# K and V projections of a first batch by weight halves, at the start of a cross-attention and FFN kernel

## The chip, the cores and the metric

The kernel runs on one core of a Trainium2 chip. The metric is the device time of one execution in microseconds; each figure is a median of several runs.

## The reference

```python
def _L0_xattn_ref(hidden_states, cross_attention_states, ...):   # 32 heads, 8 KV heads of 128
    q, k, v = (x @ wq.T), (ctx @ wk.T), (ctx @ wv.T)             # split by heads
    q, k = rmsnorm(q, q_norm_w), rmsnorm(repeat(k), k_norm_w)    # over the 128 of a head
    scores = q @ k.T / sqrt(128) + mask
    return softmax(scores) @ repeat(v) @ wo.T
x = x + _L0_xattn_ref(_layernorm(x), ctx_4096, mask, ...)        # x 2x256x512, ctx 2x512x512
x = x + _L0_ffn_ref(_layernorm(x), weight, bias, centroids, assignments)
```

The FFN is a dense 512x512 product that is kept only for the rows and columns which a softmax over 64 centroids selects. It lies at the end, far from the change.

## The kernel before

Every operand of a matmul is split into a high and a low f16 part, and a product is three matmuls (high·high, high·low, low·high). A projection of 128 context rows to 512 columns is thus 4 chunks of the 512 inputs x 3 passes = 12 matmuls (`project`). A *turn* is four 128x128 f32 transposes on TensorE.

The context has T = 8 tiles of 128 rows, TB = 4 in each of two batches. The K and V weights come in two halves of 512 columns (4 heads each). Each tile needs four projections, `k_proj(t, half)` and `v_proj(t, half)`. What follows a K projection: ScalarE squares it (`k_square`), VectorE sums the squares (`k_sum`), GpSimd makes the inverse root (`inv_rms`, two small instructions), VectorE scales the rows (`k_norm`), TensorE turns them (`k_turn`), ScalarE and VectorE write the high and low parts of kT (`k_part`, `k_low`). After a V projection come only `v_part` and `v_low`.

The order of each engine's instructions is written out by hand, and the engines meet at semaphores. SyncE issues the loads in one queue: tile 0, `wk` half 0 (four pieces of 256 KB), the two norm weights of 0.5 KB, `wv` half 0, `wk` half 1, tile 1, `wv` half 1, tiles 2 and 3, x, and then `wq`, the second batch and the rest, each behind a wait. A weight piece gets its high part from GpSimd (`w_high`) and its low part from VectorE (`w_low`, line 847, in the helper of line 843); a context tile gets its high part from ScalarE (`split_ctx`) and its low part from VectorE (`ctx_low`).

TensorE starts with tile 0 alone:

```python
            k_proj(0, 0)
            v_proj(0, 0)
            k_proj(0, 1)
            k_turn(0, 0)
            v_proj(0, 1)
```

then a loop does tiles 1 to 4, both halves of each, with one x row block per tile: layer norm, `x_turn`, and one piece of `wq` cast for the first Q projections. Tiles 5 to 7 are written out, among them the first three Q projections; then come eight groups of heads, four units of 128 queries each, with scores, softmax, PV and output projection, and the next group's Q projection and weight casts between them. The first group's softmax starts with little ahead of it; from the second on the work of units overlaps.

K projections write the banks `S[0]` and `S[1]`, K turns `S[2]` and `S[3]` (`TR`); V projections `PV` and `OP`.

## Time and profile before

| | |
|---|---|
| median of 3 runs | 471.98 us (471.68 to 472.13) |
| the profiled execution | 472.36 us |
| its span | 470.5 us |
| TensorE busy | 446.2 us, 95% |
| VectorE busy | 397.8 us, 85% |
| ScalarE busy | 284.8 us, 61% |
| GpSimd busy | 254.5 us, 54% |

The span is what the trace covers; 1.86 us of the execution lie outside it. Busy time is an average over stages: the start, the projections, the groups and the FFN each have their own limit. PE is TensorE, PEld its weight loads, DVE VectorE, ACT ScalarE, POOL GpSimd and SP SyncE. A row of the timeline merges instructions of one kind; a start is that of the first.

### The profile page before, as it was taken

How to read it: one execution, taken by the hardware profiler on the slowest of the kernel's cores; microseconds unless marked ns; L12 is line 12 of the kernel's file. 1: busy time of each engine (PE TensorE's matmuls, PEld its weight loads, DVE VectorE, ACT ScalarE, POOL GpSimd, SP SyncE). 2: the span in 40 equal slices, each digit the busy share in tenths (PEclk: the TensorE clock that was granted, in tenths of full speed). 3: DMA queues.
4: the chain of work that ended last, by engine and by line, in shares of the span. 5: the costliest groups of instructions: out<-in, count | busy, mean ns of one | idle time of the engine just before them, and what ended most of it. 6: DMA issues, size and time to landing. Idle time of an engine off the chain costs nothing.

```text
span 470.5 us, 8546 instructions
## 1 busy us (share of the span) xinstructions
PE 446.2 (95%) x2129; PEld 205.9 (44%) x2129; DVE 397.8 (85%) x842; ACT 284.8 (61%) x690; POOL 254.5 (54%) x326
## 2 busy tenths in 40 slices
PE   4799999999969999999999999999999999997994
PEld 1255555554424444444444444444444444443441
DVE  5976665578987989999999899999989999998686
ACT  2244443366676677777777777767777776774320
POOL 6733333346665666666566666665666666563200
PEclk9999999999979999999999999999999999999998
DMA  7962002004999999999989999888889897676602
GB/s 246 375 183 89 0 1 89 2 0 102 176 178 150 176 173 195 167 176 176 183 175 176 188 173 169 179 178 180 178 172 187 172 175 138 131 128 118 95 1 91
DMA packets 180520, 68.73 MB, mean 146 GB/s; under 512 B 167632, under 2 KB 167760, under 8 KB 180368
## 3 DMA queue, kind: packets, MB, share of 16 engines
q1 hardware_dynamic: 180496, 68.45, 70.8%
q8 instruction: 10, 0.16, 0.1%
q14 instruction: 14, 0.11, 0.1%
HBM read 26.22 MB, written 1.05 MB: 58 GB/s over the span
## 4 chain that ended last, share of the span: by engine, by line
PE 81%; DVE 8%; issue 4%; POOL 3%; ACT 2%; DMA 1%; DVEq 0%; SPq 0%; POOLq 0%
PE o_proj L481 17%; PE pv L464 16%; PE scores L448 15%; PE q_turn L434 7%; PE scores L332 7%; PE q_proj L434 7%; PE o_proj L332 3%; PE pv L332 3%; DVE w_parts L843 2%; PE scores L573 2%; PE q_proj L332 2%; DVE stage L1029 1%; POOL stage L1278 1%; PE scores L338 1%; DMA stage<-in_wk 1%
## 5 line engine op out<-in xcount | busy, mean ns | idle before, releaser
L1278 POOL TENSOR_SCALAR stage<-ring,inv_total 128x512 f16<-128x512 f32 x128 | 96.5, 754 | 118.9 <-DVE inv_total L1016 118.6
L738 ACT ACTIVATE ring<-ring,neg_max 128x512 f32<-128x512 f32 x128 | 92.3, 721 | 79.1 <-DVE neg_max L1023 79.1
L1029 DVE SCALAR_TENSOR_TENSOR stage<-ring,inv_wide,stage 128x512 f16<-128x512 f32 x128 | 125.8, 983 | 2.7 <-POOL stage L1278 2.6
L448 PE MATMUL scores<-kT,qT 128*128 (+1 forms) x384 | 104.3, 381 | 2.0 <-DMA qT<-stage 2.0
L1023 DVE CUSTOM_DVE_ANT_0 ring<-scores,mask 128x512 f32<-128x512 f32 x128 | 87.3, 682 | 20.2 <-PE scores L448 20.1
L464 PE MATMUL pv<-ctx_mem,vals 128*128 128x512 f16 x384 | 95.3, 386 | 1.8 <-DVE stage L843 1.7
L481 PE MATMUL o_proj<-w_parts,stage 128*128 128x512 f16 x384 | 92.3, 379 | 2.9 <-DVE stage L843 1.9
L1223 POOL TENSOR_TENSOR w_parts<-stage,w_parts 128x512 f16<-128x512 f32 (+1 forms) x68 | 79.2, 1166 | 6.0 <-issue 0.9
L464 PEld LDWEIGHTS pv<-ctx_mem,vals 128*128 (+1 forms) x384 | 37.9, 99 | 48.9 <-issue 5.5
L481 PEld LDWEIGHTS o_proj<-w_parts,stage 128*128 128x128 f16 x384 | 37.2, 98 | 49.0 <-DVE stage L843 2.9
L448 PEld LDWEIGHTS scores<-kT,qT 128*128 128x128 f16 x384 | 37.6, 98 | 47.6 <-DMA qT<-stage 2.5
L1238 POOL TENSOR_TENSOR rms<-ss_eps,neg_half 128x4 f32<-128x4 f32 x48 | 49.6, 1032 | 4.0
L859 DVE TENSOR_REDUCE ss<-squares 128x4 f32<-128x512 f32 x45 | 30.1, 669 | 16.5 <-ACT squares L624 16.3
L434 PE MATMUL q_proj<-w_parts,xT 128*128 128x512 f16 x180 | 43.7, 379 | 0.0
L332 PE MATMUL scores<-w_parts,ctx_mem 128*128 128x512 f16 x144 | 34.7, 391 | 8.1 <-DVE w_parts L843 8.1
L640 ACT ACTIVATE stage<-stage 128x512 f32<-128x512 f32 (+1 forms) x68 | 41.5, 616 | 0.0
L645 ACT CAST w_parts<-stage 128x512 f16<-128x512 f32 (+1 forms) x68 | 41.1, 605 | 0.0
L434 PE MATMUL q_turn<-w_parts,xT 128*128 128x512 f16 x168 | 40.8, 379 | 0.0
L744 ACT ACTIVATE inv_wide<-inv_total 128x1 f32<-128x1 f32 x128 | 25.9, 202 | 20.3 <-DVE inv_total L1016 19.9
L1235 POOL TENSOR_SCALAR ss_eps<-ss 128x4 f32<-128x4 f32 x48 | 9.6, 199 | 51.8 <-DVE ss L859 44.2
L624 ACT ACTIVATE squares<-scores 128x512 f32<-128x512 f32 x16 | 9.6, 597 | 31.8 <-PE scores L332 31.8
L434 PEld LDWEIGHTS q_proj<-w_parts,xT 128*128 128x128 f16 x180 | 17.6, 98 | 21.0
(106 smaller groups left out, 510.8 us busy)
## 6 DMA issues: line engine op xcount, KB each, us to landing
stage<-in_wq SPq DMA_DIRECT2D x36, 256.0 KB, 3.8
stage<-in_wo SPq DMA_DIRECT2D x32, 256.0 KB, 3.9
stage<-in_wk SPq DMA_DIRECT2D x8, 256.0 KB, 5.8
ctx_mem<-stage SPq DMA_TRANSPOSE x128, 3.2
stage<-in_wv SPq DMA_DIRECT2D x4, 256.0 KB, 5.1
ring<-in_wv SPq DMA_DIRECT2D x4, 256.0 KB, 6.4
acc<-in_x SPq DMA_DIRECT2D x1, 1024.0 KB, 9.4
stage<-in_ctx SPq DMA_DIRECT2D x1, 1024.0 KB, 5.2
```

The costliest lines, as they stand in the source:

```text
L332: last = nc.tensor.matmul(out, lhs(a, c), w[:, b, c], start=(c == 0 and n == 0), stop=(c == C - 1 and n == 2))
L434: last = nc.tensor.matmul(Q_BANK[(tt + 1) % 2][:], xT[:, a, c, tt * P:(tt + 1) * P], w_parts[:, q_slot[parity], b, c], start=(c == 0 and n ...
L448: last = nc.tensor.matmul(S[h][:], qT[:, tt, a, h * P:(h + 1) * P], kT[:, s, b * TB:(b + 1) * TB, ds(g, 1), :].rearrange("p t o k -> p t ( ...
L464: last = nc.tensor.matmul(PV[:], vals[:, a, b * TB + k, ds(g, 1), :].rearrange("p o d -> p (o d)"), pT[:, tt % 2, s, k], start=(k == 0 and ...
L481: last = nc.tensor.matmul(OP[:], attnT[:, tt % 2, a, h * P:(h + 1) * P], w_parts[:, o_slot[parity], s, h], start=(h == 0 and n == 0), stop ...
L640: nc.scalar.activation(at, at, ACT.Copy, scale=W_SCALE).then_inc(scaled_sem, 1)
L738: nc.scalar.activation(ring[:, h], ring[:, h], ACT.Exp, bias=neg_max[:, h:h + 1], scale=-1.0, accum_out=total[:, h:h + 1]).then_inc(exp_re ...
L1023: nc.vector.tensor_tensor_reduce(ring[:, h], S[h][:], mask[:, tt % QB], 1.0 / S_SCALE, BIG, ALU.add, ALU.min, neg_max[:, h:h + 1]).then_in ...
L1029: nc.vector.scalar_tensor_tensor(probs[:, h, LO], ring[:, h], inv_wide[:, h:h + 1], probs[:, h, HI], ALU.mult, ALU.subtract).then_inc(p_lo, 1)
L1223: nc.gpsimd.tensor_tensor(at(LO), stage[:, src, ds(k * N, N)], at(HI), ALU.subtract).then_inc(lo_sem, 1)
L1238: nc.gpsimd.tensor_tensor(rms[:, side], ss_eps[:, side], neg_half[:], ALU.pow).then_inc(rms_sem, 1)
L1278: nc.gpsimd.tensor_scalar(probs[:, h, HI], ring[:, h], inv_total[:, h:h + 1], P_SCALE, ALU.mult, ALU.mult).then_inc(p_hi, 1)
```

## The change

The loads of tiles 1 to 3 go right behind the first `wk` block, one tile per transfer. TensorE does 20 transposes of the identity ahead of its first projection. Then it projects the first batch's four tiles with half 0 of `wk` and of `wv` before any half 1: K of tiles 0 to 2, the turn of tile 0, K of tile 3, and then V projections and K turns in alternation. The half 1 pass follows, with the layer norm, `x_turn` and `wq` cast of one x row block in each of its four steps. Tile 4 comes after it with both halves.

The eight casts of `wk` and `wv` half 0 move from GpSimd to ScalarE (`first_high`). GpSimd keeps those of half 1, between the inverse roots. VectorE's list is reordered to match, and the second batch's tiles are cast from the third step on, two tiles ahead of the loop of before. A new index `place(t, half)` counts K and V projections in the new order; all helpers use it for semaphores and buffers. K uses four banks in rotation and is turned in the bank of its own projection, so `k_proj` n waits for `k_low` of n - 4, and a turn no longer waits for the `k_low` before it; the first V projections use four banks. The loops of this stage are unrolled on all engines.

```diff
-        TR = S[2:4]
...
-        FIRST_CTX = ((0, 1), (1, 2), (2, TB))
+        FIRST_CTX = tuple((k, k + 1) for k in range(TB))
...
+        def place(t, half):
+            return TB * half + t if t < TB else HALVES * t + half
+        def v_bank(n):
+            return (PV, OP, QP, QTB)[n] if n < TB else V_BANK[n % 2]
...
             load_weights(stage[:, WK0], wk_d[0], wk_loaded[0])
+            for n in range(1, TB):
+                load_ctx(n)
             sp.dma_start(qk_w[:, 0:1], qw_d).then_inc(norm_w_loaded, 16)
             sp.dma_start(qk_w[:, 1:2], kw_d).then_inc(norm_w_loaded, 16)
             load_weights(stage[:, WV0], wv_d[0], wv_loaded[0])
             load_weights(stage[:, WK1], wk_d[1], wk_loaded[1])
-            load_ctx(1)
             load_weights(ring_block, wv_d[1], wv_loaded[1])
-            load_ctx(2)
...
             def k_proj(t, half):
-                n = HALVES * t + half
-                if past(n, 2):
-                    pe.wait_ge(k_normed, n - 1)
-                project(S[half][:], ctx_cols(t), w_parts[:, wk_sl[half]],
-                        wk_lo[half] if isinstance(t, int) else None).then_inc(k_proj_done, 1)
+                n = place(t, half)
+                if n >= 4:
+                    pe.wait_ge(k_lo, n - 3)
+                project(S[n % 4][:], ctx_cols(t), w_parts[:, wk_sl[half]],
+                        wk_lo[half] if t == 0 else None).then_inc(k_proj_done, 1)
 
             def v_proj(t, half):
-                n = HALVES * t + half
-                if past(n, 2):
+                n = place(t, half)
+                if n >= TB:
                     pe.wait_ge(v_lo, n - 1)
-                project(V_BANK[half][:], ctx_cols(t), w_parts[:, wv_sl[half]],
-                        wv_lo[half] if isinstance(t, int) else None).then_inc(v_proj_done, 1)
+                project(v_bank(n)[:], ctx_cols(t), w_parts[:, wv_sl[half]],
+                        wv_lo[half] if t == 0 else None).then_inc(v_proj_done, 1)
 
             def k_turn(t, half):
-                n = HALVES * t + half
+                n = place(t, half)
                 pe.wait_ge(k_normed, n + 1)
-                if past(n, 2):
-                    pe.wait_ge(k_lo, n)
-                turn(TR[half], normed[:, half]).then_inc(kT_done, 1)
+                turn(S[n % 4], normed[:, n % 2]).then_inc(kT_done, 1)
...
+            for _ in range(WARM):
+                nc.tensor.transpose(QP[:, 0:P], ident[:], ident[:])
+            for t in range(3):
+                pe.wait_ge(ctx_lo, t + 1)
+                k_proj(t, 0)
+            k_turn(0, 0)
+            pe.wait_ge(ctx_lo, TB)
+            k_proj(3, 0)
             v_proj(0, 0)
-            k_proj(0, 1)
-            k_turn(0, 0)
-            v_proj(0, 1)
+            k_turn(1, 0)
+            v_proj(1, 0)
+            k_turn(2, 0)
+            v_proj(2, 0)
+            k_turn(3, 0)
+            v_proj(3, 0)
...
-            def tile_and_x(t):
-                pe.wait_ge(ctx_lo, t + 1)
-                k_proj(t, 0)
-                k_turn(t - 1, 1)
-                v_proj(t, 0)
+            for t in range(TB):
                 k_proj(t, 1)
-                k_turn(t, 0)
-                x_turn(t - 1)
+                if t >= 1:
+                    k_turn(t - 1, 1)
+                    x_turn(t - 1)
                 v_proj(t, 1)
-            with pe.Fori(1, LN_TILES) as t:
-                tile_and_x(t)
+
+            pe.wait_ge(ctx_lo, TB + 1)
+            k_proj(TB, 0)
+            k_turn(TB - 1, 1)
+            x_turn(TB - 1)
+            v_proj(TB, 0)
+            k_proj(TB, 1)
+            k_turn(TB, 0)
+            v_proj(TB, 1)
...
-                elif h < 2:
-                    pe.wait_ge(k_normed, NK - 1 + h)
                 else:
                     pe.wait_ge(k_lo, NK - 3 + h)
...
+            def first_high(slot, src, loaded, hi_sem, c):
+                act.wait_ge(loaded[c], 16)
+                nc.scalar.activation(w_parts[:, slot, HI, c], stage[:, src, c * N:(c + 1) * N], ACT.Copy,
+                                     scale=W_SCALE).then_inc(hi_sem, 1)
             act.wait_ge(ctx_loaded[0], 16)
             split_ctx(0, 0)
-            k_square(0, 0)
-            act.wait_ge(ctx_loaded[1], 16)
-            split_ctx(1, 1)
-            v_part(0, 0)
-            k_square(0, 1)
+            for c in range(C):
+                first_high(wk_sl[0], WK0, wk_loaded[0], wk_hi[0], c)
+            for t in range(1, TB):
+                act.wait_ge(ctx_loaded[t], 16)
+                split_ctx(t, t)
+                if t == 1:
+                    k_square(0, 0)
+            k_square(1, 0)
+            first_high(wv_sl[0], WV0, wv_loaded[0], wv_hi[0], 0)
+            first_high(wv_sl[0], WV0, wv_loaded[0], wv_hi[0], 1)
+            k_square(2, 0)
             act.wait_ge(qk_w_ready, 1)
             k_part(0, 0)
-            act.wait_ge(ctx_loaded[2], 16)
-            for k in range(2, TB):
-                split_ctx(k, k)
-            v_part(0, 1)
+            first_high(wv_sl[0], WV0, wv_loaded[0], wv_hi[0], 2)
+            first_high(wv_sl[0], WV0, wv_loaded[0], wv_hi[0], 3)
+            k_square(3, 0)
+            v_part(0, 0)
+            k_part(1, 0)
+            v_part(1, 0)
+            k_part(2, 0)
+            v_part(2, 0)
+            k_part(3, 0)
+            v_part(3, 0)
...
+            for t in range(TB):
                 k_square(t, 1)
-                k_part(t, 0)
-                x_part(t - 1, QTB, xT_done, t)
-                act.wait_ge(ctx1_loaded, 16)
-                split_ctx(t + TB - 1, t - 1)
-                w_high(q_slot[0], WQ_STAGE, t - 1, wq_hi, wq_scaled, t)
+                if t == 0:
+                    for k in range(C):
+                        act.wait_ge(wq_loaded[k], 16)
+                else:
+                    k_part(t - 1, 1)
+                    x_part(t - 1, QTB, xT_done, t)
+                w_scale(WQ_STAGE, t, wq_scaled)
                 v_part(t, 1)
-
-            with act.Fori(1, LN_TILES - 2) as t:
-                tile_and_x(t)
-            for t in range(LN_TILES - 2, LN_TILES):
-                tile_and_x(t)
+                w_high(q_slot[0], WQ_STAGE, t, wq_hi, wq_scaled, t + 1)
+                if t >= 2:
+                    act.wait_ge(ctx1_loaded, 16)
+                    split_ctx(TB + t - 2, t - 2)
+            k_square(TB, 0)
+            k_part(TB - 1, 1)
+            x_part(TB - 1, QTB, xT_done, TB)
+            v_part(TB, 0)
+            k_square(TB, 1)
+            k_part(TB, 0)
+            split_ctx(TB + 2, 2)
+            v_part(TB, 1)
+            split_ctx(TB + 3, 3)
...
             ctx_low(0, 0)
             for c in range(C):
                 w_low(wk_sl[0], stage[:, WK0], c, wk_hi[0], wk_lo[0])
-            for c in range(C):
-                w_low(wv_sl[0], stage[:, WV0], c, wv_hi[0], wv_lo[0])
+            ctx_low(1, 1)
+            ctx_low(2, 2)
+            k_sum(0, 0)
+            ctx_low(3, 3)
             dve.wait_ge(norm_w_loaded, 32)
             nc.vector.tensor_tensor(qk_w[:, 2:3], qk_w[:, 0:1], qk_w[:, 1:2], ALU.mult).then_inc(qk_w_step, 1)
             dve.wait_ge(qk_w_step, 1)
             nc.vector.tensor_scalar(qk_w[:, 3:4], qk_w[:, 2:3], -K_SCALE, None, ALU.mult).then_inc(qk_w_ready, 1)
             dve.wait_ge(qk_w_ready, 1)
-            k_sum(0, 0)
-            for c in range(C):
+            k_sum(1, 0)
+            def v0_low(c):
+                w_low(wv_sl[0], stage[:, WV0], c, wv_hi[0], wv_lo[0])
+            def k1_low(c):
                 w_low(wk_sl[1], stage[:, WK1], c, wk_hi[1], wk_lo[1])
-            ctx_low(1, 1)
+            def v1_low(c):
+                w_low(wv_sl[1], ring_block, c, wv_hi[1], wv_lo[1])
             k_norm(0, 0)
+            v0_low(0)
+            v0_low(1)
+            k_norm(1, 0)
+            k_sum(2, 0)
+            v0_low(2)
+            v0_low(3)
+            k_low(0, 0)
+            k_norm(2, 0)
+            k1_low(0)
+            k_sum(3, 0)
+            k1_low(1)
             v_low(0, 0)
-            for c in range(C):
-                w_low(wv_sl[1], ring_block, c, wv_hi[1], wv_lo[1])
-            k_sum(0, 1)
-            k_low(0, 0)
-            ctx_low(2, 2)
-            k_norm(0, 1)
-            v_low(0, 1)
-            ctx_low(3, 3)
+            k_norm(3, 0)
+            k_low(1, 0)
+            k1_low(2)
+            v_low(1, 0)
+            k1_low(3)
+            k_low(2, 0)
+            v1_low(0)
+            v1_low(1)
+            v_low(2, 0)
+            k_low(3, 0)
+            v1_low(2)
+            v1_low(3)
+            v_low(3, 0)
...
+            for t in range(TB):
+                k_sum(t, 1)
+                nc.vector.bn_stats(ln_stats[:, 0], acc[:, t]).then_inc(ln_step, 1)
+                if t >= 1:
+                    k_low(t - 1, 1)
+                dve.wait_ge(ln_step, 2 * t + 1)
                 nc.vector.bn_aggr(ln_mv[:, 0], ln_stats[:, 0]).then_inc(ln_step, 1)
+                k_norm(t, 1)
+                dve.wait_ge(ln_step, 2 * t + 2)
                 nc.vector.tensor_scalar(ln_var[:, 0:1], ln_mv[:, 0, 1:2], EPS, X_SCALE ** -2,
                                         ALU.add, ALU.mult).then_inc(ln_var_ready, 1)
+                if t >= 1:
+                    x_low(t - 1, QTB, t)
+                v_low(t, 1)
+                dve.wait_ge(ln_rstd_ready, t + 1)
+                nc.vector.tensor_scalar(ring[:, 0], acc[:, t], ln_mv[:, 0, 0:1], ln_rstd[:, 0:1],
                                         ALU.subtract, ALU.mult).then_inc(xn_ready, 1)
+                if t >= 2:
+                    ctx_low(TB + t - 2, t - 2)
+            k_sum(TB, 0)
+            k_low(TB - 1, 1)
+            k_norm(TB, 0)
+            x_low(TB - 1, QTB, TB)
+            v_low(TB, 0)
+            k_sum(TB, 1)
+            k_low(TB, 0)
+            k_norm(TB, 1)
+            ctx_low(TB + 2, 2)
+            v_low(TB, 1)
+            ctx_low(TB + 3, 3)
...
+            def k_inv_rms(n):
+                inv_rms(n % 2, k_ss, k_eps, k_rms, n)
+            k_inv_rms(0)
+            k_inv_rms(1)
+            w_high(wk_sl[1], stage[:, WK1], wk_loaded[1], wk_hi[1], 0)
+            k_inv_rms(2)
+            w_high(wk_sl[1], stage[:, WK1], wk_loaded[1], wk_hi[1], 1)
+            k_inv_rms(3)
+            for c in range(2, C):
                 w_high(wk_sl[1], stage[:, WK1], wk_loaded[1], wk_hi[1], c)
             for c in range(C):
                 w_high(wv_sl[1], ring_block, wv_loaded[1], wv_hi[1], c)
+            for t in range(TB):
+                k_inv_rms(TB + t)
+                pool.wait_ge(ln_var_ready, t + 1)
                 nc.gpsimd.tensor_tensor(ln_rstd[:, 0:1], ln_var[:, 0:1], neg_half[:, 0:1],
                                         ALU.pow).then_inc(ln_rstd_ready, 1)
+                w_low(q_slot[0], WQ_STAGE, t, wq_hi, t + 1, wq_lo)
+            k_inv_rms(HALVES * TB)
+            k_inv_rms(HALVES * TB + 1)
```

Left out: the same use of `place` in the helpers of ScalarE and VectorE, and, in the last two pieces, the removed lines.

## Rows read from the trace of the kernel before

**Rows 1.** The page: the span and the busy time of each engine.
```profile
span 470.5 us, 8546 instructions
...
PE 446.2 (95%) x2129; PEld 205.9 (44%) x2129; DVE 397.8 (85%) x842; ACT 284.8 (61%) x690; POOL 254.5 (54%) x326
```

**Rows 2.** The chain of waits, 0 to 140: start us, us, what, instructions.
```profile
7.06 7.17 DVE w_parts L843 x7
...
24.23 2.59 PE scores L332 x12
...
70.91 2.59 PE scores L332 x12
...
93.38 0.44 PE scores L338 x4
...
96.84 2.60 PE q_proj L332 x12
...
136.99 4.00 PE pv L464 x9
```

**Rows 3.** Stretches: us, busy of each engine (instructions), clock, DMA share, GB/s.
```profile
0.00:24.00 24.00, 13.60 (x52) 4.67 (x53) 18.25 (x25) 5.94 (x9) 15.94 (x28) 1.00 0.88 306
41.52:53.19 11.67, 11.67 (x61) 6.05 (x60) 8.06 (x15) 5.60 (x10) 4.12 (x6) 1.00 0.00 0
```

**Rows 4.** Timeline, 4 to 18: start us, us, engine, line, operation [idle before].
```profile
4.00 0.63 ACT L617 ACTIVATE ctx_mem<-stage 128x512 f16<-128x512 f32 x1 [1.98 <-DMA stage<-in_ctx]
...
4.81 1.02 POOL L1216 TENSOR_SCALAR w_parts<-stage 128x512 f16<-128x512 f32 x1 [3.17 <-DMA stage<-in_wk]
...
5.86 0.69 DVE L843 SCALAR_TENSOR_TENSOR w_parts<-stage,w_parts 128x512 f16<-128x512 f32 x1 [0.51 <-POOL w_parts L1216]
...
6.70 1.44 PE L332 MATMUL scores<-w_parts,ctx_mem 128*128 128x512 f16 x3 [6.70 <-DVE w_parts L843]
...
14.16 0.56 DVE L895 TENSOR_TENSOR qk_w<-qk_w 128x1 f32<-128x1 f32 x1
...
15.42 0.63 ACT L617 ACTIVATE ctx_mem<-stage 128x512 f16<-128x512 f32 x1 [3.66 <-DMA stage<-in_ctx]
...
17.54 0.68 DVE L843 SCALAR_TENSOR_TENSOR w_parts<-stage,w_parts 128x512 f16<-128x512 f32 x1
```

**Rows 5.** One weight load each, fourth of wk, first of wv: issue, landing.
```profile
L245 SPq DMA_DIRECT2D stage<-in_wk x1: 432/432/432, 2.6 to 2.6; - x1
...
DMA to landing us min/median/max: 4.8/4.8/4.8
...
L245 SPq DMA_DIRECT2D stage<-in_wv x1: 432/432/432, 4.0 to 4.0; - x1
...
DMA to landing us min/median/max: 4.9/4.9/4.9
```

**Rows 6.** Groups, 42 to 53.66: busy us, mean ns of one | idle before.
```profile
L863 DVE TENSOR_TENSOR normed<-scores,rms 128x512 f32<-128x512 f32 x3 | 2.1, 691 | 1.1 <-POOL rms L1238 1.1
L1238 POOL TENSOR_TENSOR rms<-ss_eps,neg_half 128x4 f32<-128x4 f32 x2 | 2.0, 1008 | 0.2
L859 DVE TENSOR_REDUCE ss<-squares 128x4 f32<-128x512 f32 x2 | 1.4, 686 | 2.5 <-ACT squares L624 2.5
...
L843 DVE SCALAR_TENSOR_TENSOR kT<-scores,qk_w,kT 128x512 f16<-128x512 f32 x1 | 0.7, 734 | 0.0
...
L843 DVE SCALAR_TENSOR_TENSOR vals<-o_proj,vals 128x512 f32 x1 | 0.7, 677 | 0.0
```

**Rows 7.** Timeline, 35 to 37, GpSimd and VectorE.
```profile
35.52 1.15 POOL L1223 TENSOR_TENSOR w_parts<-stage,w_parts  x1 [0.25 <-issue]
...
36.51 0.72 DVE L843 SCALAR_TENSOR_TENSOR ctx_mem<-stage,ctx_mem  x1
```

**Rows 8.** DMA, 0 to 24 and 24 to 36: last load's landing; code packets, MB, share.
```profile
ring<-in_wv SPq DMA_DIRECT2D x4, 256.0 KB, 6.4
...
q8 instruction: 1, 0.02, 0.7%
```

More of the change, by code:

```diff
@@ L26 @@
 BIG = 3.0e38
+WARM = 20
 X_SCALE = 2.0 ** 6
@@ L620, in k_square @@
             def k_square(t, half):
[L621 to L624 removed]
+                n = place(t, half)
+                act.wait_ge(k_proj_done, n + 1)
+                if n >= 2:
+                    act.wait_ge(k_ss, n - 1)
+                nc.scalar.activation(squares[:, n % 2], S[n % 4][:], ACT.Square).then_inc(k_sq, 1)
             def k_part(t, half):
[L627 removed]
+                n = place(t, half)
+                act.wait_ge(kT_done, n + 1)
                 nc.scalar.activation(kT[:, HI, ds(t, 1), half * GH:(half + 1) * GH].rearrange("p o g k -> p (o g k)"),
[L629 removed]
+                                     S[n % 4][:], ACT.Copy, scale=qk_w[:, 3:4]).then_inc(k_hi, 1)
             def v_part(t, half):
[L632 removed]
+                n = place(t, half)
+                act.wait_ge(v_proj_done, n + 1)
                 nc.scalar.activation(vals[:, HI, ds(t, 1), half * GH:(half + 1) * GH].rearrange("p o g d -> p (o g d)"),
[L634 removed]
+                                     v_bank(n)[:], ACT.Copy,
                                      scale=V_SCALE / (C_SCALE * W_SCALE)).then_inc(v_hi, 1)
@@ L923, in _ @@
             dve.wait_ge(x_loaded, 16)
-            def tile_and_x(t):
-                tt = t - 1
-                k_sum(t, 0)
-                nc.vector.bn_stats(ln_stats[:, 0], row(acc, tt)).then_inc(ln_step, 1)
-                k_low(t - 1, 1)
-                counted = held(dve, 2 * t - 1)
-                dve.wait_ge(x_loaded, 16)
-                dve.wait_ge(ln_step, counted)
+            for t in range(TB):
[4 more added lines that the diff above has]
+                dve.wait_ge(ln_step, 2 * t + 1)
@@ L932, in tile_and_x @@
                 nc.vector.bn_aggr(ln_mv[:, 0], ln_stats[:, 0]).then_inc(ln_step, 1)
-                k_norm(t, 0)
-                dve.wait_ge(ln_step, 2 * t)
+                k_norm(t, 1)
+                dve.wait_ge(ln_step, 2 * t + 2)
                 nc.vector.tensor_scalar(ln_var[:, 0:1], ln_mv[:, 0, 1:2], EPS, X_SCALE ** -2,
                                         ALU.add, ALU.mult).then_inc(ln_var_ready, 1)
-                v_low(t, 0)
-                dve.wait_ge(ln_rstd_ready, t)
-                nc.vector.tensor_scalar(ring[:, 0], row(acc, tt), ln_mv[:, 0, 0:1], ln_rstd[:, 0:1],
-                                        ALU.subtract, ALU.mult).then_inc(xn_ready, 1)
@@ L941, in tile_and_x @@
-                k_sum(t, 1)
-                k_low(t, 0)
-                k_norm(t, 1)
-                x_low(tt, QTB, t)
-                ctx_low(t + TB - 1, t - 1)
-                v_low(t, 1)
-            with dve.Fori(1, LN_TILES - 2) as t:
-                tile_and_x(t)
-            for t in range(LN_TILES - 2, LN_TILES):
-                tile_and_x(t)
+                if t >= 1:
+                    x_low(t - 1, QTB, t)
+                v_low(t, 1)
+                dve.wait_ge(ln_rstd_ready, t + 1)
```

49 lines of the change are left out of this document (11 added, 38 removed).

## The prediction

> **What bounds the kernel now.** I read the page first. The span is 470.5 us; the profiled execution took 472.36, so 1.86 lie around the span, and its time is 0.38 above the 471.98 median of the three runs. TensorE is busy 95% of the span [rows 1], so the question is where the other 5% is.
>
> The chain of waits answers that [rows 2]. Before 24.23 its longest piece is seven of VectorE's low parts in 7.17 us. From 24.23, where `k_proj(1, 0)` starts, to 70.91, where `k_proj(5, 0)` starts, there are 46.68 us, and the work in between is 16 projections at 2.59 and 12 turns at 0.44, together 46.72: no gap. By 70.91 TensorE has done 20 projections and 13 turns, 57.5 us of work, so 13.4 us are lost, all of them before 24.23. The stretches say the same: in 0 to 24 TensorE is busy 13.60 us [rows 3], and a part of that runs slowly (below).
>
> Two causes show in the first instructions [rows 4]. Only tile 0 is there: ScalarE gets tile 1 at 15.42, after a wait on its transfer, and until then TensorE has four projections to do. Their weight pieces come 1.02 us apart (7.17 us for seven), where three matmuls at full pace take 0.65 (2.59 / 4). VectorE alone takes 0.68 for a low part; beside GpSimd's casts one takes 1.02 or so. The first three matmuls take 1.44, about 0.43 each against 0.216 later: the pace of the lower clock level (1.2 against 2.4 GHz), though the clock column reads 1.00.
>
> Behind 70.91 nothing is fixed in time. TensorE's pieces go on to the `q_proj` at 96.84, which releases the softmax chain of the first group, and that ends in the `pv` of 136.99 [rows 2]. If `k_proj(5, 0)` starts earlier, all of it moves as one piece. So I look for one number: when `k_proj(5, 0)` starts in the changed kernel, with the same 20 projections and 13 turns ahead of it.
>
> **The change part by part.**
>
> **Loads.** SyncE issues tiles 1 to 3 right behind the first weight block. The fourth `wk` piece lands at 2.6 + 4.8 = 7.4, and the transfer that now has the next place lands at 4.0 + 4.9 = 8.9 [rows 5], with two tiny loads ahead of it that go behind the tiles. So tile 1 lands at 8.9 at the latest; at the earliest 0.7 behind the last `wk` piece (256 KB at the 0.7 us spacing of the later pieces, an estimate), 8.1. Tiles 2 and 3 follow by about 10.5. The other weight blocks come some 2.4 us later than before, but their use moves back by much more: the V half 0 is first used at about 18.
>
> **First projection.** ScalarE does the eight casts of `wk` and `wv` half 0 in place of GpSimd; I cost one at its cast of a context tile, 0.63, same shape and types [rows 4]. Piece 0 is there at about 4.75: cast to 5.4, low part to 6.1, and 0.15 later (6.55 to 6.70 in rows 4) TensorE starts at 6.25. Piece 3: 7.4, cast to 8.1, low part to 8.8, matmuls 8.95 to 9.6. GpSimd is idle there, so the low parts run at 0.68.
>
> **Second and third.** Tile 1: 8.1 to 8.9, split 0.63, low part 0.69, 0.15: `k_proj(1, 0)` starts at 9.65 to 10.45. Tile 2's split is queued on ScalarE behind the square of tile 0 (9.75 to 10.35), so it is split by 11.0 and its low part done at 11.7, before `k_proj(2, 0)` can start (12.25 to 13.05) and no stall.
>
> **First turn.** `k_turn(0, 0)` can start when `k_proj(2, 0)` ends, 14.85 to 15.65, and needs `k_norm(0, 0)`. VectorE's order from 11.7: `k_sum(0, 0)` to 12.3, `ctx_low(3)` to 12.9, the two `qk_w` steps (0.78 from 14.16 to the next instruction at 14.94; first of them in rows 4) to 13.7, `k_sum(1, 0)`, whose square ends at 12.95 to 13.85, to 14.5, `k_norm(0, 0)` to 15.0 or 15.2. So the turn starts between 15.1 and 15.65. I take 15.4.
>
> **From there to `k_proj(5, 0)`.** 17 projections and 13 turns, 44.03 + 5.72 = 49.75, if TensorE never waits: 65.15. I checked each wait. `v_proj(0, 0)` at 18.4 needs four low parts; ScalarE casts pieces 2 and 3 behind `k_part(0, 0)` by 18.0, VectorE's low parts end at 18.3 and 18.9, and are wanted at 19.7 and 20.4. Later turns wait for a norm, which follows its projection by a square 0.6, a sum 0.69, GpSimd's two steps 1.2 and a norm 0.69, 3.5 us with the hops [rows 6]; one V projection and other work lie between. `v_proj(0, 1)` at 32.7 needs the last low part of `wv` half 1, about 31.3; this is the smallest margin, 1.4 us. GpSimd's casts of the second halves, 8 of them, run from 16 to 27, over VectorE's list; I counted the slower 1.02 for the low parts they meet.
>
> **Second half.** Layer norm, x turn and Q cast of a tile now have one iteration of 2 projections and 2 turns, 6.06 us, where they had 11.67. VectorE is busy 8.06 us in an iteration of before [rows 3]; less one sum, one norm, one `k_low`, one `v_low` (0.69 + 0.69 + 0.73 + 0.68) [rows 6] that is 5.3, 87% of 6.06. From an iteration's start its list runs: square 3.4, sum 4.1, statistics 4.7, `k_low` 5.4, norm 6.3 (after GpSimd's 1.2), `x_low` 7.1, `v_low` 7.7, x row 8.3; TensorE turns that row at 6.06 + 2.59 + 0.44 = 9.1, 0.8 of margin. It holds if VectorE isn't slowed.
>
> **At nothing.** Banks turned in place, the wait for `k_lo` three projections back (long done), the first scores' wait (the same PE order ahead of them), the second batch's tiles cast earlier, the unrolled loops: TensorE's own queue covers them. Without this cover each is worth a projection's wait, at most 2.59.
>
> **The 20 warm transposes.** They run from 1.5, before any data is there. At 0.11 each (0.44 for four) they end at 3.7, at the half pace at 5.9: before 6.25, so free. If neither the load nor the pace overlapped as it does in a turn (0.21, twice that at the lower level), they would end at 10.1: `k_turn(0, 0)` at about 17.9, 2.5 us lost. I take free, since a turn, four such transposes, takes 0.44 in the chain [rows 2].
>
> Whether they raise the clock no row shows. The Trainium skill (TensorE: Matmul & The Clock Gate, Part 4) says that transposes don't count as work for the clock. By that rule the first projection would begin at the lower level as before, the first turn would come at 16.1 (rival B) and the sum would lose 0.7; no run here shows which holds.
>
> **Sum.** 70.91 - 65.15 = 5.8 off the span: 464.7, with the 1.86 around it 466.6 against this execution's 472.36, and against the median 466.2.
>
> **Rivals.**
>
> A, the sum above: with the first turn at 15.1 to 15.65 the gain is 6.1 to 5.5, so 465.9 to 466.5, and 0.25 more on either side for the spread of the runs (471.68 to 472.13).
>
> B, a slow first projection: the matmuls at 0.43 from 6.25. Then piece 2 ends at 10.2, piece 3 at 10.9, the first turn comes at 16.1 and the time is 466.9. For: before, this projection started at 0.43 a matmul. Against: TensorE has now had over 2 us of instructions ahead of it. The clock-gate page's rule named above is this rival.
>
> C, VectorE becomes the bound of the second half. For: 5.3 of 6.06 is close, and beside GpSimd's casts a low part grew by 0.4. One such growth on three of its ops that touch SBUF alone is 6.5 an iteration, 0.4 over, 1.6 to 2 in four: 468. It ends slower than before if the growth is over 1.45 more than the slack of 0.76 in each iteration, that is from six of its eight wide ops on: at all eight 2.5 x 4 = 10, 476. Against: the GpSimd work here is `w_low`, and beside one of before VectorE's `ctx_low` takes 0.72 [rows 7].
>
> D, code: the unrolled loops are new instructions to fetch, and early fetches share a full queue, where a 256 KB load takes 6.4 us to land [rows 8]. One fetch that isn't ahead eats the gain (472.4), two make it slower (479). Against: one 0.02 MB fetch in 24 to 36 with no TensorE gap there [rows 8]. The Trainium skill (Runtime: NRT & Kernel Launch, Instruction fetch mechanics) says straight code is fetched ahead and taken branches are what stalls; the gapless loop of before doesn't show such a stall.
>
> E, the shift is given back in the first group: 472. For: a transfer or ScalarE's Q work could be late there. Against: all its loads are issued earlier than before.
>
> F, the transposes end at 10.1, as worked out above: 468.7. Nothing in the trace speaks for it.
>
> **The numbers.** A 0.58, B 0.19, C 0.09 (0.02 of it slower), D 0.06 (0.03 same, 0.03 slower), E 0.03, F 0.05. About 0.2%, 0.9 us, is what a measurement of this kernel can tell from no change. Faster 0.89, same 0.06, slower 0.05. The time is A's, 466.2. The range goes from 465.3 (A's lower end, and the turn at 14.85 should its norm be early) to 468.6, which takes in B and the mild C and leaves out F, D, E and the rest of C, under 0.2.
>
> **What would show it.** `k_proj(5, 0)` at 65.15 and the first `pv` of the long chain at 131.2; first projection from 6.25; three matmuls in 0.8 (B: 1.44); no wait of TensorE after 16. A wait at `x_turn` or `k_turn` in 33 to 54 is C; an idle TensorE with nothing named as releaser is D; an early `k_proj(5, 0)` with `pv` still near 137 is E. The sum is wrong if tile 1 lands much after 8.9 or the small norm weights, now behind the tiles, land after 13.

## The result, and the profile after

The changed kernel takes 466.51 us (median of 4 runs, 465.45 to 467.02), the kernel before beside it 471.83 (470.35 to 472.13): a ratio of 0.9884, 95% interval 0.9867 to 0.9902, faster by 1.2%. The forecast was 466.2, with 465.3 to 468.6 as its range. The profiled execution took 466.94; its span is 465.1 against 470.5 [rows 1], 5.4 less.

First the chain of waits of the changed kernel (start us, us, what, instructions), which answers to [rows 2]:

```profile
2.60 5.62 DMA stage<-in_wk
8.90 0.70 DVE w_parts L885
9.65 6.00 PE scores L340 x27
...
37.33 1.38 DVE ring L1008
38.76 0.66 PE q_turn L346 x4
...
65.78 2.59 PE scores L340 x12
...
91.71 2.60 PE q_proj L340 x12
...
131.86 4.00 PE pv L481 x9
```

The seven low parts on VectorE are gone from it. It now begins with the fourth `wk` piece in flight, one cast and one low part, and from 9.65 on it is TensorE. `k_proj(5, 0)` starts at 65.78 and not 70.91, 5.13 earlier; `q_proj` and the first `pv` move by the same 5.13. Nothing of the shift is lost between 65.78 and 131.86.

Two stretches, the same as in [rows 3] (us, busy of PE, PEld, DVE, ACT, POOL with instructions, clock, DMA share, GB/s):

```profile
0.00:24.00 24.00, 20.38 (x100) 11.04 (x101) 15.28 (x26) 12.38 (x20) 8.76 (x20) 1.00 0.93 321
41.52:53.19 11.67, 11.67 (x64) 6.32 (x62) 10.63 (x19) 7.09 (x13) 5.55 (x8) 1.00 0.00 1
```

TensorE is busy 20.38 of the first 24 us against 13.60, though part of that is the 20 transposes. In the second stretch it still has no gap, and VectorE went from 8.06 to 10.63 of 11.67: 5.5 in a step of 6.06, where the prediction had 5.3.

The start on the timeline (start us, us, engine, line, operation, tiles, count, idle before):

```profile
1.53 3.75 PE L379 MATMUL q_proj<-ident 128*128 128x128 f32 x20 [1.53 <-POOL ident L1282]
...
6.40 0.81 PE L340 MATMUL scores<-w_parts,ctx_mem 128*128 128x512 f16 x3 [1.12 <-DVE w_parts L885]
...
8.23 0.63 ACT L671 ACTIVATE w_parts<-stage 128x512 f16<-128x512 f32 x1 [0.50 <-DMA stage<-in_wk]
...
8.90 0.69 DVE L885 SCALAR_TENSOR_TENSOR w_parts<-stage,w_parts 128x512 f16<-128x512 f32 x1 [0.44 <-ACT w_parts L671]
...
15.49 0.66 PE L346 MATMUL scores<-ident,normed 128*128 128x128 f32 x4
```

The first three matmuls take 0.81, not the 1.44 of [rows 4]: full pace. Piece 4 landed at 2.6 + 5.6 = 8.2, the cast and the low part follow without a pause, and its matmuls start at 9.65. (The first turn starts at 15.49 here and, with the ends of matmuls made free of overlap, at 15.65 in the chain; the sums below take the chain.)

Then the one wait of the second half, at the first `x_turn`: the timeline of 37 to 39.5.

```profile
37.26 1.16 POOL L1294 TENSOR_TENSOR w_parts<-stage,w_parts 128x512 f16<-128x512 f32 x1
37.33 1.37 DVE L1008 TENSOR_SCALAR ring<-acc,ln_mv,ln_rstd 128x512 f32<-128x512 f32 x1
...
38.75 0.42 PEld L346 LDWEIGHTS q_turn<-ident,ring 128*128 128x128 f32 x4 [0.38 <-DVE ring L1008]
```

The x row takes 1.37, and GpSimd's low part lies beside nearly all of it. TensorE's weight load waits 0.38 for it. The list of TensorE's waits does not name this one, since the matmul that follows has no idle time of its own; the chain and the row of the weight load do.

Laid out as four terms, the profiled execution is: first turn at 15.65 (forecast 15.4), 50.13 from there to `k_proj(5, 0)` (49.75), 66.08 on to the first `pv` (66.08 before), and 333.24 to the end of the span (333.5 before). The span came out 0.4 over the forecast of 464.7, as +0.25 +0.38 -0.26. The last term is nothing that the prediction reckoned with: the same end of the span takes 332.2 to 333.5 in most profiles below and 330.7 in two. Each experiment below is read by the same four terms.

### The profile page after: what moved, and what is told of

It is laid out like the page before. It is cut to its first block, busy times and chain, and to the rows that moved or that the text cites. A ratio compares the mean times of both kernels' runs of the same rounds, so it can differ in the third digit from the quotient of the medians.

```text
span 465.1 us, 8420 instructions
## 1 busy us (share of the span) xinstructions
PE 447.5 (96%) x2149; PEld 209.6 (45%) x2149; DVE 397.3 (85%) x842; ACT 289.7 (62%) x698; POOL 247.4 (53%) x318
## 4 chain that ended last, share of the span: by engine, by line
PE 82%; DVE 6%; issue 4%; POOL 3%; ACT 2%; DMA 1%; SPq 0%; DVEq 0%; POOLq 0%
PE o_proj L498 17%; PE pv L481 16%; PE scores L465 15%; PE q_turn L453 7%; PE scores L340 7%; PE q_proj L453 7%; PE o_proj L340 3%; PE q_proj L340 2%; PE pv L340 2%; PE scores L590 2%; POOL stage L1353 1%; DVE stage L1100 1%; DMA stage<-in_wk 1%; PE scores L346 1%; PE q_turn L346 1%
## 5 line engine op out<-in xcount | busy, mean ns | idle before, releaser
L1294 POOL TENSOR_TENSOR w_parts<-stage,w_parts 128x512 f16<-128x512 f32 x68 | 79.2, 1165 | 6.7 <-ACT w_parts L665 1.6
L660 ACT ACTIVATE stage<-stage 128x512 f32<-128x512 f32 x68 | 41.6, 616 | 0.0
L665 ACT CAST w_parts<-stage 128x512 f16<-128x512 f32 x68 | 41.0, 604 | 0.0
L340 PE MATMUL scores<-w_parts,ctx_mem 128*128 128x512 f16 x144 | 33.1, 379 | 2.1 <-DVE w_parts L885 2.1
L453 PEld LDWEIGHTS q_proj<-w_parts,xT 128*128 128x128 f16 x180 | 17.6, 98 | 21.0
L1087 DVE RECIPROCAL inv_total<-total 128x1 f32<-128x1 f32 x128 | 19.9, 155 | 6.7 <-ACT ring L780 6.5
```

The costliest lines, as they stand in the source:

```text
L340: last = nc.tensor.matmul(out, lhs(a, c), w[:, b, c], start=(c == 0 and n == 0), stop=(c == C - 1 and n == 2))
L453: last = nc.tensor.matmul(Q_BANK[(tt + 1) % 2][:], xT[:, a, c, tt * P:(tt + 1) * P], w_parts[:, q_slot[parity], b, c], start=(c == 0 and n ...
L660: nc.scalar.activation(at, at, ACT.Copy, scale=W_SCALE).then_inc(scaled_sem, 1)
L1294: nc.gpsimd.tensor_tensor(at(LO), stage[:, src, ds(k * N, N)], at(HI), ALU.subtract).then_inc(lo_sem, 1)
```

## The experiments

Each kernel was timed, in 5 to 12 runs, beside the kernel before, and each ratio is to those runs of before. The first four experiments ran together, then the next four, then the last three; ratios compare across these groups better than medians.

**The changed kernel again.** No edit.

> The changed kernel as it is, timed beside the three others on one chip. Theory: the sum holds, 5.1 to 5.8 us less than the kernel before, ratio 0.988 to 0.989. Rival: the first measurement caught a lucky phase, and the ratio is nearer 0.991 (4 us).

466.74 (465.08 to 467.46), ratio 0.9898 [0.9875, 0.9921]. The kernel is faster again, by 4.7 between the medians, less than the expected 5.1 to 5.8; the interval takes in both the theory and the rival. The spread, 2.4 us, is wider than that of the first four runs, and the profile shows where a part of it may come from (timeline, TensorE):

```profile
1.53 4.53 PE L379 MATMUL q_proj<-ident 128*128 128x128 f32 x20 [1.53 <-POOL ident L1282]
7.84 9.22 PE L340 MATMUL scores<-w_parts,ctx_mem 128*128 128x512 f16 x36 [1.78 <-DVE w_parts L885]
```

Here the first `wk` piece landed later, TensorE idled 1.78 after its transposes, and the 36 matmuls of the first three projections took 9.22 where 36 at 0.216 take 7.8. The first turn came at 17.07 and not at 15.65. The stage of 50.13 and the 66.10 behind it are unchanged.

**No transposes ahead.**

```diff
-WARM = 20
+WARM = 0
```

> The changed kernel without the 20 transposes ahead of the first projection. Theory: the transposes raise the clock. Without them the first three matmuls take 1.44 us instead of 0.81 and the half pace lasts some 3.4 us from 6.4, so the first projection ends at 10.7 to 11.1 instead of 10.3 and the time is 0.3 to 0.8 longer than the changed kernel's. Rival, from the rule that transposes don't count as work for the clock: the first three matmuls take 0.81 without them too, and the time is the same within 0.2.

467.37 (466.06 to 468.96), ratio 0.9922 [0.9897, 0.9947]; first turn at 16.88.

```profile
6.45 10.43 PE L340 MATMUL scores<-w_parts,ctx_mem 128*128 128x512 f16 x36 [6.45 <-DVE w_parts L885]
```

The same 36 matmuls take 10.43 from an early start at 6.45: the slow first pace of [rows 4] is back, so the transposes are what took it away. In the time, the difference to the kernel with them is 0.6 (467.37 against 466.74). That is of the size expected, but it lies inside the spread of both, so the times do not show it.

**The casts back on GpSimd.**

```diff
-            for c in range(C):
-                first_high(wk_sl[0], WK0, wk_loaded[0], wk_hi[0], c)
...
+            for c in range(C):
+                w_high(wk_sl[0], stage[:, WK0], wk_loaded[0], wk_hi[0], c)
```

(and the same for the four pieces of `wv`.)

> The changed kernel with the eight casts of the first halves back on GpSimd, the V ones between the first inverse roots. Theory: a cast there takes 1.0 instead of 0.63 and meets VectorE's low parts, so the last piece of the first projection is 0.5 later and the kernel 0.5 to 1.5 slower than the changed one. Rival: the loads set the pace of the first projection, TensorE waits for them anyway, and the time is within 0.2 of the changed kernel's.

467.02 (466.62 to 468.19), ratio 0.9916 [0.9897, 0.9935]: 0.3 from the changed kernel, which neither shows the expected 0.5 to 1.5 nor rules it out. The first turn came at 17.72, 2.07 later than in the changed kernel's profile, but the rows show that most of this is not the casts (timeline of TensorE, then the stretch of 8 to 12 as in [rows 3]):

```profile
7.23 0.81 PE L340 MATMUL scores<-w_parts,ctx_mem 128*128 128x512 f16 x3 [1.41 <-DVE w_parts L879]
8.74 8.98 PE L340 MATMUL scores<-w_parts,ctx_mem 128*128 128x512 f16 x33 [0.70 <-DVE w_parts L879]
...
8.00:12.00 4.00, 3.30 (x9) 1.13 (x9) 2.90 (x4) 0.63 (x1) 1.78 (x3) 0.61 1.04 340
```

The first `wk` piece landed 0.8 later than there, and 33 matmuls took 8.98 where 33 at 0.216 take 7.1: the granted clock had fallen, to 0.61 on average of this stretch. What the casts themselves cost at the start can't be told apart from these. From the first turn on the stage took 50.53, 0.40 more; that part of the price does not come from the late start, since the changed kernel's second profile has 50.13 behind a late start too. The profile gives all this back by another 2.5 behind the first `pv` (330.7 to the end and not 333.24), of which more below.

**The x row ahead of GpSimd's low part.** GpSimd's low part of a `wq` piece waits until the step's x row is written.

```diff
+                pool.wait_ge(xn_ready, t + 1)
```

> The changed kernel with one wait more: GpSimd's low part of the Q weights waits for the normalised x row. Theory: that row takes 1.38 us in the changed kernel against 0.54 before because GpSimd's low part starts just ahead of it and keeps VectorE from the memory; with the wait the row takes 0.54 again, the first x turn no longer waits, the sixth tile's K projection starts at 65.4 instead of 65.8 and the time is 0.4 less. Rival: the row is slow for a reason of its own (its operands), takes 1.38 with the wait too, and the time doesn't move.

466.36 (463.79 to 468.13), ratio 0.9890 [0.9861, 0.9918]. The groups of 30 to 60 (busy us, mean ns of one | idle before), first of the changed kernel, then of this one:

```profile
L1008 DVE TENSOR_SCALAR ring<-acc,ln_mv,ln_rstd 128x512 f32<-128x512 f32 x4 | 5.5, 1381 | 0.1
```

```profile
L1008 DVE TENSOR_SCALAR ring<-acc,ln_mv,ln_rstd 128x512 f32<-128x512 f32 x4 | 2.2, 539 | 0.1
```

Alone, the x row takes 0.54; beside GpSimd it takes 1.38, four times of four. The stage is 49.77 us here, 0.36 less, and 0.02 from the forecast's 49.75: the whole miss of that term is this wait. In the time 0.36 is below the noise, and the profiled execution of this kernel was its slowest one (first turn at 17.59, behind a load that landed late).

**More transposes.**

```diff
-WARM = 20
+WARM = 40
```

> The changed kernel with 40 transposes instead of 20. Theory: in some executions the first weight piece lands late, TensorE idles 1.8 to 2.4 us after the 20 transposes and the clock is at its lower level for 2.5 to 3 us of the first projections; 40 transposes reach to about 7.5, no matmul of the first three projections runs at half pace, the first K turn comes 7.4 to 7.7 us after the fourth weight piece's landing (it was 7.45 in one profile and 8.8 to 9.2 in two) and the median is 0.5 to 1.2 us less than the changed kernel's. Rival: the added transposes delay the first projection by as much as the clock gives, and the median is the same within 0.3.

466.27 (465.52 to 466.88), ratio 0.9886 [0.9865, 0.9908].

```profile
1.53 7.15 PE L379 MATMUL q_proj<-ident 128*128 128x128 f32 x40 [1.53 <-POOL ident L1282]
8.52 7.93 PE L340 MATMUL scores<-w_parts,ctx_mem 128*128 128x512 f16 x36
```

The 36 matmuls run at full pace although the load was late again, since nothing idles between. But the transposes themselves last to 8.7, and the turn comes at 16.45: what is won in pace is paid in the wait for the last transposes. 20 and 40 give the same time within the noise; the expected gain of 0.5 to 1.2 is not there, and the rival named this reason.

**Turns without V projections between.**

```diff
-            v_proj(0, 0)
             k_turn(1, 0)
-            v_proj(1, 0)
             k_turn(2, 0)
-            v_proj(2, 0)
+            v_proj(0, 0)
             k_turn(3, 0)
+            v_proj(1, 0)
+            v_proj(2, 0)
             v_proj(3, 0)
```

> The changed kernel with the second and third K turn directly behind the fourth K projection, and the fourth turn behind the first V projection. Theory: a V projection between two turns covers the 3.5 us from a projection to its norm; without it the third turn waits about 1.5 us and the fourth about 2.3, and the kernel is 2.5 to 4 us slower than the changed one. Rival: VectorE has slack there, the norms come early, and it loses less than 0.5.

472.11 (469.84 to 474.39; a twelfth run took 596.07 at a granted clock of 0.753 and is left out of the ratio; without it the median is 472.05), ratio 1.0006 [0.9985, 1.0028]: the whole gain is gone, 5.6 us against the changed kernel, where 2.5 to 4 were expected. TensorE's waits of 0 to 130 (us in total, times, longest):

```profile
PE scores L346 <- DVE normed L905: 3.5, 2, 2.0
PE scores L340 <- DVE w_parts L885: 2.0, 2, 1.8
```

and the chain of the same kernel:

```profile
22.40 0.66 PE scores L346 x4
23.05 2.60 PE pv L340 x12
...
27.65 0.66 PE scores L346 x4
28.31 4.28 PE o_proj L340 x12
...
73.13 2.59 PE scores L340 x12
```

The two waits for a norm, 3.5 us, are the price that was expected. What was not: behind the second, a projection takes 4.28 in place of 2.59, 1.7 us more, and the granted clock of 28 to 32 is 0.61. From the first turn to `k_proj(5, 0)` this profile has 55.77 us against 50.13, 5.6 more: 3.5, 1.7, and 0.4 that is not accounted for. Here a wait costs itself and then a slow projection; behind the first of the two the projection kept its pace (2.60). The profiled execution is the slowest of the eleven, so others may lack a part of this.

**The kernel before with ScalarE's casts alone.**

```diff
+            for c in range(C):
+                first_high(wk_sl[0], WK0, wk_loaded[0], wk_hi[0], c)
+            for c in range(C):
+                first_high(wv_sl[0], WV0, wv_loaded[0], wv_hi[0], c)
```

(on ScalarE, and the eight `w_high` of GpSimd taken out; order of work as before.)

> The kernel before with one part of the change alone: the eight casts of the first K and V halves on ScalarE, in the old order. Theory: the first V projection ends with its weights' landing, near 13.5 instead of 15.1, GpSimd gets to the second halves earlier, and the fourth projection starts at about 19.7 instead of 21.5; 1 to 2 us less than before, so the casts are a third of the gain at most and the order of the halves the rest. Rival: the casts are most of the gain, 4 us or more.

471.26 (470.62 to 472.13), ratio 0.9998 [0.9981, 1.0015]. The expectation missed: no gain. Its chain of waits:

```profile
5.92 6.83 DMA stage<-in_wk
...
15.21 1.04 POOL w_parts L1226
...
19.62 2.64 DVE w_parts L853 x3
22.30 1.47 PE o_proj L332 x6
...
70.45 2.59 PE scores L332 x12
```

With the casts of half 0 out of the way half 1 is next: its first `wk` piece, issued at 5.92, lands at 12.75, GpSimd casts the `wk` pieces till 16.25, and `v_proj(0, 1)`, which starts at 20.27, waits for VectorE's low parts of `wv` half 1, piece by piece, till 22.30. `k_proj(5, 0)` comes 0.46 earlier. Four projections for one tile need all four weight blocks at once, whoever casts them.

**The kernel before with early tiles alone.**

```diff
+            load_ctx(1)
+            load_ctx(2)
             sp.dma_start(qk_w[:, 0:1], qw_d).then_inc(norm_w_loaded, 16)
...
-            load_ctx(1)
             load_weights(ring_block, wv_d[1], wv_loaded[1])
-            load_ctx(2)
```

> The kernel before with another part alone: tiles 1 to 3 loaded right behind the first K half, in the old order of work. Theory: the order of work can't use them, and each weight block behind lands some 2.4 us later, so the kernel is 0.5 to 2.4 us slower than before. Rival: missing tiles are what holds TensorE up, and it is faster by 1 us or more.

472.83 (470.80 to 473.88), ratio 1.0028 [1.0014, 1.0042]: slower by 1.3 by the ratio, 1.5 by the medians, as the theory said. `k_proj(5, 0)` comes at 72.21, 1.30 later than before: the tiles arrive ahead of `wv`, but the old order of work wants `wv` first.

**The second batch's tiles one step later.**

```diff
-                if t >= 2:
+                if t >= 3:
                     act.wait_ge(ctx1_loaded, 16)
-                    split_ctx(TB + t - 2, t - 2)
+                    split_ctx(TB + t - 3, t - 3)
```

(with the low parts on VectorE alike, and tile 5 in the step of tile 4.)

> The changed kernel with the second batch's context tiles cast one step later on ScalarE and VectorE (tile 4 in the step of x row 3, tile 5 in the step of tile 4), as the loop of before did it; nothing else differs. Theory: the two-ahead cast is needed once tile 4 no longer lies in a loop of its own: k_proj(4, 0), at about 53.9, then waits for a low part that ends at about 57.4, so TensorE stands still 3 to 3.5 us there, k_proj(5, 0) comes 53.1 to 53.7 us behind the first K turn in place of 50.13, and the median is 469.5 to 470.5 (more if the clock falls behind the wait). Rival: VectorE's list has slack in these steps, the wait is under 0.5 us, and the median is 466.3 to 467.3.

471.76 (470.22 to 473.35), ratio 1.0000 [0.9986, 1.0013]: again the whole gain. Its chain:

```profile
9.74 6.00 PE scores L340 x27
...
56.79 0.69 DVE ctx_mem L886
57.52 2.76 PE scores L340 x12
...
69.37 2.59 PE scores L340 x12
...
135.51 4.00 PE pv L481 x9
```

`k_proj(4, 0)` starts at 57.52, 3.41 later than in the changed kernel (54.11), of which 0.09 is a later start; TensorE waits 3.3 there for the low part, as expected. The clock column stays at 1.00 behind this wait. The profiled execution took 470.78 and accounts for its whole distance to the changed kernel's: 3.59 up to `k_proj(5, 0)`, 0.06 and 0.25 behind it. The medians lie 5.2 apart, 1.4 more than the two profiles (3.84), and above the expected 469.5 to 470.5. By the mean granted clock of each run they fall in two groups: nine runs at 0.985 or 0.986 took 471.14 to 473.35, three at 0.988 to 0.991, the profiled one among them, 470.22 to 470.94. So the slower runs are those with the lower clock; where in them it fell no trace shows.

**Filling TensorE's waits ahead of the first `pv`.** Transposes of the identity into the two score banks.

```diff
+                    if first_group and tt == 3:
+                        pe.wait_ge(max_ready, R * u - R + 1)
+                        for _ in range(18):
+                            nc.tensor.transpose(S[0][:, 0:P], ident[:], ident[:])
...
+                        if first_group and (tt, h) == (3, 0):
+                            pe.wait_ge(max_ready, R * u - R + 2)
+                            for _ in range(14):
+                                nc.tensor.transpose(S[1][:, 0:P], ident[:], ident[:])
```

> The changed kernel with TensorE kept busy where it waits ahead of the first PV of the first group: 18 transposes of the identity go into a bank of scores ahead of the last unit's wait for its Q, 14 more into the other bank behind its first scores. Theory: in the changed kernel TensorE idles some 2.2 and 1.5 us around 127 to 132, and what follows runs at the lower clock level (PEclk 0.50 to 0.67 in 132 to 140); the rest of the span from the first pv on is 332.2 to 333.3 us with that stretch and 330.7 in the two runs without it. With the waits filled the clock column stays near 1.00 in 128 to 142, the rest is 330.6 to 331.0, the first pv comes where it came (66.1 us behind k_proj(5, 0)), and the median is 1.5 to 2.8 us less than that of the changed kernel, 463.7 to 465.2. Rival: the lower level there has another cause than the idle time, or it costs nothing that the chain sees: the clock column or the rest stays as it was, median 466.3 to 466.9. Second rival: the transposes delay the scores that the softmax waits for: first pv later by up to the 32 transposes' 3.5 us, median up to 470.

464.32 (463.77 to 465.93), ratio 0.9856 [0.9839, 0.9873]. The stretches of 128 to 132 and 132 to 140 (the clock is the third number from the end), and the first `pv`, of the changed kernel:

```profile
128.00:132.00 4.00, 0.96 (x4) 0.35 (x5) 3.83 (x7) 3.22 (x9) 3.02 (x4) 0.83 0.81 156
132.00:140.00 8.00, 8.00 (x26) 3.03 (x24) 4.79 (x12) 4.16 (x11) 3.58 (x7) 0.66 1.04 176
...
131.86 4.00 PE L481 MATMUL pv<-ctx_mem,vals 128*128 128x512 f16 x9 [1.54 <-DVE stage L885]
```

and of this one:

```profile
128.00:132.00 4.00, 3.62 (x28) 2.64 (x26) 4.00 (x9) 3.07 (x8) 2.53 (x3) 1.00 0.66 125
132.00:140.00 8.00, 8.00 (x39) 3.61 (x37) 6.83 (x16) 5.65 (x16) 5.06 (x6) 1.00 1.09 181
...
131.25 2.10 PE L482 MATMUL pv<-ctx_mem,vals 128*128 128x512 f16 x9 [0.38 <-DVE stage L894]
```

Both are busy for all of 132 to 140; one does 26 matmuls in it, the other 39. The clock stays at 1.00, the nine matmuls of the `pv` take 2.10 in place of 4.00, and from its start to the end of the span there are 330.75 us in place of 333.24. The gain was bought without moving any needed work. The interval overlaps that of the changed kernel (0.9867 to 0.9902) by little, and the mean granted clocks of the runs hardly at all: 0.994 to 0.999 in the five runs with the fill, 0.989 to 0.995 in the ten without it. Of the eleven profiles without the fill the stretch is slow in nine; in two, with the casts on GpSimd and with the early tiles alone, the same two waits (1.8 to 2.0 each) are followed by full pace and 330.7. So the waits are what the slow stretch follows on, but it does not follow every time. The kernel before has the same waits (2.0 and 1.7) and the same slow stretch, and its runs bear this out: of 29 beside the second group of experiments, seven had a mean granted clock of 0.997 or 0.998 and took 469.45 to 470.11, twelve had 0.989 and took 471.73 to 472.67. The profiles of before and after are both of the 0.989 kind, so this does not make the gain of the change. The fill was not tried on the kernel before.

**Three edits together.** The fill above, the x row ahead of GpSimd, and WARM = 30.

> The changed kernel with three small edits at once: 30 transposes ahead of the first projection in place of 20, GpSimd's low part behind the layer norm of its step (the x row alone with VectorE), and the transposes at the two waits ahead of the first PV. Theory: the three act at different places and their gains add: the first K turn at 15.6 to 16.5, from there to k_proj(5, 0) 49.77 us (50.13 in the changed kernel), 66.1 to the first pv, 330.6 to 331.0 from there to the end: span 462.1 to 463.4, median 463.5 to 464.8, better than both kernels. Rival: what one edit gives is lost at the next wait: the rest stays at 332 to 333.3, or the stage at 50.1, and the median is 466.0 to 466.8.

464.17 (463.77 to 464.90), ratio 0.9841 [0.9828, 0.9854], the lowest median of the study; this interval and the changed kernel's do not meet. The chain:

```profile
10.04 6.06 PE scores L341 x27
...
65.81 2.59 PE scores L341 x12
...
132.18 1.94 PE pv L482 x9
```

The first turn came at 16.1, and 49.7 later `k_proj(5, 0)`, with 330.4 behind the `pv`; in between 66.37 where 66.1 was expected, since the last unit's scores still wait 0.5 for the Q transfer behind the fill. Against the fill alone (464.32) no difference can be told: 0.36 won at the x row is partly lost there, and the two profiled executions differ in the first load by more (the fourth `wk` piece landed at 7.5 in that one, at 8.6 in this one).

## Where the prediction was right, and which of its steps missed

**What bounds the kernel**: right for this change. What it won lay ahead of `k_proj(5, 0)`: 5.13 of the 5.4 come from there. But it was not all that could be won: the slow stretch behind the waits before the first `pv`, which the prediction did not look at, is worth another 2.5.

**First projection and loads**: it was to start at 6.25 and started at 6.40. The fourth piece's matmuls were to start at 8.95 and started at 9.65, because the piece took 5.6 to land and not the 4.8 of [rows 5]. This step missed, and the first turn came only 0.25 later than forecast, since `k_proj(1, 0)` could not start before 9.65 to 10.45 anyway, for tile 1 (landed at 8.9, as forecast; the start was at 10.30). The runs since show that one landing is no constant: over the 13 profiles the first `wk` piece took from 3.4 to 5.3 and the fourth from 4.8 to 6.2. Taking one row for it was the weakest choice in this part. That the first turn came within 0.25 is in part luck of that execution: of the six profiles with the same casts and 20 transposes, three have it at 15.0 to 15.7 and three at 17.1 to 17.6.

**Rival B, the clock**: out in the profiled execution (0.81, not 1.44, and a turn at 15.65), but a slow first projection comes in others. The Trainium skill (TensorE: Matmul & The Clock Gate, Part 4) says that transposes don't count as work for the clock. These runs don't agree. Without the transposes the 36 matmuls took 10.43. With them, the transposes themselves speed up while they run: 20 in 3.75 here, where 20 took 4.53 in the two profiles in which they did not speed up. In the four profiles with 20 or 30 of them where TensorE idled 0.3 to 1.1 behind them, the matmuls ran at full pace, but for the first three of one profile (1.03 for 0.81). In the four where a late load left it idle for 1.4 to 2.4, the slow pace came back and the first turn came at 17.1 to 17.7, later than the 16.1 that B gave, since the load was late too. In three of these four the column shows the fall, to 0.50, the lower level of 1.2 GHz, between 9 and 11; in the fourth (the changed kernel again) the transposes had not sped up, and it reads 1.00 throughout, as it does at the slow start of [rows 4]. So B's slow projection is true of some executions, together with an idle TensorE behind a late load; that transposes count for nothing is not borne out.

**Stage of 49.75**: it took 50.13. The step that failed is "it holds if VectorE isn't slowed" with [rows 7] as the evidence against rival C. Those two operations lie beside each other for only 0.16 us (35.52 + 1.15 = 36.67, against 36.51), so a `ctx_low` of 0.72 said nothing about a VectorE operation that runs beside GpSimd for its whole length. When the x row does, it takes 1.38, 0.84 more, and at the first `x_turn` this used up the margin, which was 0.46 (0.84 less 0.38) and not the forecast's 0.8, and left a wait of 0.38. C's mechanism is real; its price was 0.36 once and not 1.6 to 2: the x row is slowed in all four steps, but TensorE waits for it only in the first, and the second stretch above has no gap.

**Rivals D and E**: out. There is no gap in TensorE that nothing is named for between 24 and 127, and 66.08 us lie between `k_proj(5, 0)` and `pv` in both kernels. **F**: out; the transposes end at 5.3.

**Edits put at nothing**: true of the changed kernel. But the price without cover was put at "at most 2.59", and the second batch's tiles cast one step later cost 3.3 at their wait, and 5.2 in the medians. That edit is no side matter; neither is the V projection between two turns (5.6). Neither of the two single parts that could be tried on the kernel before gave a gain, and one of them costs 1.3; in the new order too the casts on ScalarE can't be told from those on GpSimd in the medians. So the gain belongs to the order of work, one weight half at a time, together with the early tiles that it needs; these two were not tried apart in the new kernel.

## What to carry to other kernels

When the work ahead of a first result has all its operands arriving at once, ask which order needs the fewest of them first; faster casts or earlier loads by themselves only show the next late operand. To cost two engines beside each other, take a row in which they overlap for their whole length, not one in which they touch. And look for the stretches where TensorE waits shortly and then runs slowly: here 32 useless transposes in two such waits were worth 2.5 us of the span, 2.2 between the medians of 466.51 and 464.32.

## What the runs showed of the hardware

- A float32 VectorE scaling of 128x512 takes 0.54 alone and 1.38 beside a GpSimd tensor operation of 1.16: less than the sum of both, 1.70, and it ended 0.28 after GpSimd's (38.70 against 38.42). With GpSimd's operation behind it, it is back at 0.54.
- After two waits of 2.2 and 1.5 on TensorE the granted clock was 0.66 over 8 us, 0.50 (the level of 1.2 GHz) in the first half of them, with 26 matmuls where 39 ran with the waits filled. Transposes of float32 serve as the filling, at 0.11 to 0.12 each (18 in 2.13).
- Float32 transposes of 128x128 ahead of the first matmul sped up while they ran: 40 took 7.15, where 40 at the 0.227 of those that did not speed up (20 in 4.53) would take 9.1. The 36 matmuls behind them took 7.93, against 10.43 with no transposes.
- The landing time of the same 256 KB load at the start varies by 1.9 us between the profiled executions (3.4 to 5.3). The first turn of the kernels with the changed start (casts on ScalarE, transposes ahead) varies from 15.0 to 17.6, late where the loads of the first `wk` pieces are late.
